# Split expert weights that begin 192 bytes later in each partition

### What is the reference?

```python
def ffn(hidden_states, gate_w, Wg, Wu, Wd, Ws_g, Ws_u, Ws_d):   # 16 experts, 512 hidden features, 128 tokens each
    ...
    topk_w, topk_idx = jax.lax.top_k(scores, cap)
    x_tok = jnp.take_along_axis(hidden_states[:, None, :, :], topk_idx[..., None], axis=2)
    g = jnp.einsum('becd,efd->becf', x_tok, Wg)
    u = jnp.einsum('becd,efd->becf', x_tok, Wu)
    h = jax.nn.gelu(g, approximate=False) * u
    eo = jnp.einsum('becf,edf->becd', h, Wd) * topk_w[..., None]
    ...
    return out + shared      # the shared expert: the same with Ws_g, Ws_u, Ws_d on every token

x = x + attn_a(layernorm(x)); x = x + ffn(layernorm(x))
x = x + attn_b(layernorm(x)); x = x + ffn(layernorm(x))
```

### What was edited?

Two buffers that nothing reads or writes are declared, one of 48 float32 (192 bytes) ahead of the split weights and one of 80 (320 bytes) behind them. All buffers behind the second one move by 512 bytes. `experts` is called for both expert stages.

```diff
         raw = sb("raw", [P, PIECES, BANK])
+        sb("shift_weights", [P, 48])
         w_high = [sb(f"w_high{n}", [P, PIECES, BANK], F32R) for n in range(2)]
         w_low = [sb(f"w_low{n}", [P, PIECES, BANK], F32R) for n in range(2)]
+        sb("shift_back", [P, 80])
         tok = sb("tok", [P, 2, TH, D])
```

### What does the profiler show before the change?

One profiled execution on the slowest core, in us unless ns is written; L12 is line 12 of the kernel. 1 busy time (PEld: TensorE's weight loads), 2 busy tenths in 40 slices (PEclk: granted clock), 3 DMA queues, 4 the chain that ended last, 5 costly groups with the idle time before them and its releaser, 6 DMA issues. The chain is left out here.

```text
span 3448.8 us, 54437 instructions
## 1 busy us (share of the span) xinstructions
PE 3224.5 (93%) x18644; PEld 2597.9 (75%) x18644; DVE 2147.2 (62%) x4068; ACT 1405.4 (41%) x2587; POOL 1122.0 (33%) x1049
## 2 busy tenths in 40 slices
PE   7999989999999997698998989989879999999997
PEld 6778768888888886566666666666658888888886
DVE  5666647745554553778777687776747755455453
ACT  2333333333444432446454464544633333443342
POOL 2111100005776764211302113021100004676775
PEclk9999989999999998899999999999989999999999
DMA  2111132233444453202012020120122233445453
GB/s 74 61 49 49 35 106 82 89 115 87 94 99 109 94 114 58 53 1 62 25 37 61 0 61 25 37 61 0 50 89 77 91 116 75 107 94 114 97 113 46
DMA packets 200883, 242.12 MB, mean 70 GB/s; under 512 B 15936, under 2 KB 166976, under 8 KB 200768
## 3 DMA queue, kind: packets, MB, share of 16 engines
q1 hardware_dynamic: 151616, 173.59, 16.0%
q0 software_dynamic: 49152, 67.14, 11.4%
HBM read 140.02 MB, written 83.89 MB: 65 GB/s over the span
## 5 line engine op out<-in xcount | busy, mean ns | idle before, releaser
L1104 ACT ACTIVATE f_act_out<-f_bank_g 128x512 f32<-128x512 f32 x384 | 229.5, 598 | 921.1 <-PE f_bank_g L93 921.0
L1252 DVE TENSOR_TENSOR f_h<-f_bank_u,f_act_out 128x512 f32<-128x512 f32 x384 | 265.6, 692 | 383.6 <-ACT f_act_out L1104 177.6
L93 PE MATMUL f_bank_o<-f_w_high,f_h_high 128*128 128x256 f32 x1536 | 434.8, 283 | 5.9 <-DVE f_h_low L1257 5.9
L93 PE MATMUL f_bank_o<-f_w_high,f_h_low 128*128 128x256 f32 x1536 | 434.6, 283 | 0.0
L93 PE MATMUL f_bank_o<-f_w_low,f_h_high 128*128 128x256 f32 x1536 | 434.6, 283 | 0.0
L1923 DVE TENSOR_REDUCE b_row_peak<-b_bank_s 128x1 f32<-128x1024 f32 x256 | 311.8, 1218 | 29.1 <-PE b_bank_s L1726 28.9
L93 PE MATMUL f_bank_g<-f_xt_high,f_w_high 128*128 128x512 f32 x768 | 313.1, 408 | 13.1 <-DVE f_w_low L966 7.6
L1736 PE MATMUL b_bank_t<-ident,b_prob 128*128 128x128 f32 x2048 | 274.6, 277 | 52.2 <-ACT b_prob L1619 52.2
L1736 PEld LDWEIGHTS b_bank_t<-ident,b_prob 128*128 128x128 f32 x2048 | 230.9, 144 | 100.5 <-issue 50.1
L93 PEld LDWEIGHTS f_bank_o<-f_w_high,f_h_high 128*128 128x128 f32 x1536 | 294.0, 191 | 12.7 <-DVE f_h_low L1257 6.8
L93 PE MATMUL f_bank_g<-f_xt_low,f_w_high 128*128 128x512 f32 x768 | 301.7, 393 | 0.0
(11 more groups left out here) (233 smaller groups left out, 6971.3 us busy)
## 6 DMA issues: line engine op xcount, KB each, us to landing
f_tok<-xn SPq DMA_DIRECT2D x32, 512.0 KB, 4.3
f_res<-x SPq DMA_DIRECT2D x32, 512.0 KB, 3.9
f_raw<-in_L_ffn_Wg SPq DMA_DIRECT2D x32, 512.0 KB, 4.3
f_raw<-in_L_ffn_Wu SPq DMA_DIRECT2D x32, 512.0 KB, 5.3
f_raw<-in_L_ffn_Wd SPq DMA_DIRECT2D x32, 512.0 KB, 7.2
a_x<-in_x SPq DMA_DIRECT2D x8, 1024.0 KB, 5.4
x<-a_x SPq DMA_DIRECT2D x8, 1024.0 KB, 4.3
xn<-a_xn SPq DMA_DIRECT2D x8, 1024.0 KB, 4.5
```

What stands on the lines that cost most here:

```text
L93: ins = pe.matmul(out, a(k), b(k), start=(first and n == 0), stop=(last and n == total - 1))
L1104: act.activation(act_out[:, f % 2, :], g_bank[f % 2][:, :], ACT.Gelu).then_inc(gelu_done[f % 2], 1)
L1252: dve.tensor_tensor(h[:, f % 2, :], u_bank[f % 2][:, :], act_out[:, f % 2, :], ALU.mult)\
```

### How long did it take before?

| what | before |
|---|---|
| median time, three runs | 3458.28 us |
| the profiled execution's own time | span 3448.8 us |
| TensorE busy | 3224.5 us, 93% of the span |
| TensorE busy, 900 to 1340 us (routed experts, first expert stage) | 437.91 of 440 us, clock 1.00 |
| VectorE, ScalarE, GpSimd busy there | 225.97, 177.44, 310.55 us |
| output matmuls, both expert stages | 3 x 1536, mean 283 ns |
| gate and up matmuls, both expert stages | 6 x 768, mean 390 to 408 ns |

### What was expected?

TensorE was taken to bound both expert stages, its matmuls back to back. Output matmuls gain 30.7 us, gate and up matmuls lose 16.1, in sum 14.6: 3458.3 - 14.6 = 3443.7 us, range 3412 to 3474 us.

### Did it help?

Change in run time: -0.63%.

With the change the kernel takes 3433.71 us (median of four runs, 3433.03 to 3435.50). Beside it the kernel before took 3456.74 us, so it is 23.0 us faster: the ratio is 0.9937, with a 95% interval from 0.9924 to 0.9950, which is 17 to 26 us.

What follows compares the result with a forecast made beforehand.

Steps and rivals of the forecast that it cites:

- the pitch of a matmul hangs on the distance between the streamed and the held start: Expert stages: split weights move 192 bytes modulo 512 from tokens and hidden tiles; if that sets the pitch, 14.6 us gained.
- Output matmuls, 30.7 us forecast: Expert stages, 256-column matmuls streaming the weights: pitch from 0.1200 to 0.1133 us, 4608 gain 6.7 ns each, 30.7 us.
- Gate and up matmuls, 16.1 us of loss forecast: Expert stages, 512-column matmuls holding the weights: pitch from 0.2265 to 0.230 us, 4608 lose 3.5 ns each, 16.1 us.
- its weak term: The gate and up loss: only five attention matmuls show 0.230 us; if only a transition, no loss and about 3428 us.
- the run that was read: Attention stage, 256-column matmuls streaming the split weights: 2.04 us over 18 steps, 0.1133 us each, taken as the output pitch afterwards.

### Why was the prediction right?

**What the change does.** It shifts the split weights against what they are multiplied with. Before, the streamed operand and the held one of every expert matmul start at the same place in a partition modulo 512 bytes; afterwards they lie 192 bytes apart. (Distance means that here, and pitch the time from the start of one matmul to the start of the next.) The output matmuls, which stream the weights over held hidden tiles, then follow each other faster: of their 96 groups of 48, 89 settle at 113.3 ns and seven at 117.8, where all had 120.0. That takes 25.0 us off both expert stages; the gate and up matmuls, which hold the weights, give 5.8 us back. Both lie on TensorE, which is busy for over 99% of these stages, so the stages are 19.4 us shorter, inside the interval of the measured gain of 23.0 us. With all buffers moved together, so that the weights begin where the change puts them but the distances are those of before, the ratio was 1.0002 and all groups stood at 120.0 ns. With the weights left in place and everything that they meet moved by 320 bytes, the same two distances modulo 512, it was 0.9943, against 0.9937 with the change. That is the cause of the measured time: the two distances, of the output matmuls and of the gate and up matmuls, not the place of the weights, not a wait, not a transfer.

**The prediction said that the pitch of a matmul hangs on the distance between the streamed and the held start.** It forecast a kernel 14.6 us faster, 3443.7 us, and 23.0 us and 3433.7 us were measured. It took the pitches from the attention stage before it, where the split weights already lie 192 bytes past the tokens modulo 512. This held in its direction for both kinds of matmul. Where the output distance is 0 every group has 120.0 ns; at every other output distance that was tried it has 117.8 or 113.3.

**Output matmuls, 30.7 us forecast, 25.0 measured.** The forecast gave 113.3 ns to all 4608. The mean step is 114.4 instead (the steps from an output matmul to the next instruction that are under 260 ns, 526.9 us over 4605), since the first half dozen of each group come at 114 to 120, seven groups stay at 117.8 and 13 steps of the last group ran at the lower clock.

**Gate and up matmuls, 16.1 us of loss forecast, 5.8 measured.** This is the term that was mis-sized. It took 0.230 us from four steps in attention that stand just after other work, and set it against 0.2265 us, which the kernel before has only in a settled run. Four steps just after an output product, first of the kernel before and then with the change:

```profile
1004.12 0.40 PE L93 MATMUL f_bank_g<-f_xt_high,f_w_high 128*128 128x512 f32 x1
...
1005.05 0.39 PE L93 MATMUL f_bank_g<-f_xt_low,f_w_high 128*128 128x512 f32 x1
```

```profile
999.60 0.39 PE L93 MATMUL f_bank_g<-f_xt_high,f_w_high 128*128 128x512 f32 x1
...
1000.51 0.39 PE L93 MATMUL f_bank_g<-f_xt_low,f_w_high 128*128 128x512 f32 x1
```

They take 0.93 and 0.91 us; the median over 94 such places is 232.5 ns a step before and 228.5 with the change. So there the matmuls became faster. In a settled run they became slower, 229.1 against 226.5 ns, and over all steps under 260 ns the change costs 229.2 against 227.7 ns, 1.5 ns each. The prediction called this its weak term, but the doubt was only whether the 0.230 us would last; that the kernel before was slow at such places as well was not considered. The two errors have opposite signs, 5.7 us less gain and 10.3 us less loss, and the stages lost 19.4 us where 14.6 were forecast.

**What the prediction had by luck.** It took for granted that the output distance alone decides the output pitch. It does not: with weights and tokens both moved by 192 bytes, which leaves the output matmuls as the change has them and gives the gate and up matmuls the distance of before, 81 of 96 groups fell to 117.8 ns and the kernel took 3443.03 us (ratio 0.9963). The stage that the prediction read shows the same. There, in the trace of the kernel before, the eight runs of short matmuls that directly follow long ones settle at 113.3 or 113.4 ns, the run that was read among them; of the seven that follow another product, four settle at 117.7 or 117.8 ns, at the same distance. One of these:

```profile
137.38 0.28 PE L93 MATMUL a_bank_s<-a_w_high,a_xt_low 128*128 128x256 f32 x1
...
139.50 0.28 PE L93 MATMUL a_bank_s<-a_w_high,a_xt_low 128*128 128x256 f32 x1
```

These 18 steps take 2.12 us, 117.8 ns each, where the 18 that the prediction used take 2.04. Read there, the gain would have come to some 10 us and the forecast, with the loss of 16.1 us, to a slower kernel. The run that was read has ahead of it long matmuls whose held weights lie 192 bytes past the streamed tokens, as the gate and up matmuls do with the change. Over all eleven traces 76 of 88 such runs and 44 of the 77 others settle at 113.3 ns, so what stands ahead goes with the pitch but does not fix it.

The Trainium skill says on the page "TensorE: Matmul & The Clock Gate", in "Step-by-step: what each phase is for", that the streamed operand and the load of the next weights use two independent read ports, and that the load does not steal bandwidth from the running matmul. If that were all that bears on the pitch, the change would be worth nothing, 3456.7 us as before; the 113.3 against 120.0 ns and the 3433.7 us show that the places of the two operands bear on it too.

**What stays open.** No run shows what in the chip makes the distance count. Nor is it settled what the distance counts by: 512 bytes fits all runs, and so does 256. Moved by 64 bytes alone, the hidden tiles have the change's output distance modulo 256 but not modulo 512, and they gave 15 groups at 113.3 ns, just as the change's own output distance did once the gate and up distance was put back. The middle output pitch of 117.8 is (113.3 + 2 x 120.0)/3, but the steps themselves do not alternate between 113 and 120: with weights and tokens moved, all 2511 steps behind the 16th matmul in such groups, but for the last groups of the stages, take 117 to 119 ns.

That the gate and up matmuls ahead bear on which pitch a group of output matmuls settles at is borne out by two pairs of runs with the same output distance modulo 512. With the gate and up distance of the change, 89 groups (the change) and 83 (tokens and hidden tiles moved by 320 bytes) hold 113.3 ns; with theirs at 0, only 15 (weights and tokens moved by 192) and 18 (hidden tiles alone moved by 320). The step that decides it is not shown. Of those 15 and 18 all but three lie among the first eleven groups of a stage, and the three are last groups, so something else that differs along the stage has a part in it.

### What carries over to other kernels?

Where matmuls that each load new weights stand back to back, and their start-to-start pitch is more than their columns at the granted clock (120.0 ns here, where 256 columns at 2.4 GHz are 106.7), the places of the two operands in a partition are worth a trial: it costs an unused buffer or two of some hundred bytes, and the pitch, read over thirty steps, tells at once what each kind of matmul made of it. Look at every product that reads the moved tile, as held and as streamed operand, since one move can speed up the one and slow down the other: 64 bytes lost 13 us here, in one run, where 192 gained 23. A pitch taken from elsewhere in the trace holds only together with the work that stands ahead of it: read several runs of the same matmuls, and compare steps at like places in a run.

### What did the runs show that was not expected?

Once settled, by the 17th matmul of a group, the output pitch has one of three values and nothing between, and the rest of the 48 matmuls hold it: 113.3, 117.8 and 120.0 ns for 256 columns at a granted clock of 1.00. Where only one held operand in three was moved, by 64 bytes, all three matmuls of a product changed to 117.8 ns together. And one layout can hold two of the values within one execution: with weights and tokens moved by 192 bytes, 15 groups ran at 113.3 and 81 at 117.8 ns.

At the lower granted clock the distance cost nothing. In the sixteen last groups that ran partly at it, these steps average 213.2 to 213.5 ns, which is 256 columns at 1.2 GHz, with the distance 0 (all buffers or only the tokens moved) as with any other; with only the tokens moved, the granted clock was 0.50 from 1363.2 to 1365.0 us.
